# Moving the sum, the norm, the transpose and the split of x across the stage boundaries of an eight-stage transformer kernel

## The chip, the cores and the metric

The kernel runs on all 8 NeuronCores of one Trainium2 chip (two dies of four cores). Each core takes one of the 8 batch entries and works alone on it; no core waits for another. A core has five engines with queues of their own: TensorE (PE, with its weight loads shown as PEld), VectorE (DVE), ScalarE (ACT), GpSimd (POOL) and SyncE (SP, used here for DMA issues). The metric is the device time in microseconds of the slowest core.

## What is computed

x has 512 tokens of 128 numbers per core. It passes four layers, each an attention and a feed-forward part, and after each of the eight parts it is summed with the part's output and normed:

```python
x = L0_attn_x
x = _layernorm(x + _L0_attn_ref(x, ...), axis=-1)     # stage A0, causal softmax attention
x = _layernorm(x + _L0_ffn_ref(x, ...), axis=-1)      # M0, a shared and 12 gated experts, top 2
x = _layernorm(x + _L1_attn_ref(x, ...), axis=-1)     # L1 and F1, linear attention and GELU
x = _layernorm(x + _L1_ffn_ref(x, ...), axis=-1)      # T1, ternary weights
x = _layernorm(x + _L2_attn_ref(x, ...), axis=-1)     # A2, cross attention
x = _layernorm(x + _L2_ffn_ref(x, ...), axis=-1)      # M2, 8 experts and 4 pass-through, top 2
x = _layernorm(x + _L3_attn_ref(x, ...), axis=-1)     # A3
x = _layernorm(x + _L3_ffn_ref(x, ...), axis=-1)      # F3, a product with one matrix
```

`_layernorm` subtracts the mean and divides by the root of the variance plus 1e-5. `_L1_attn_ref` itself starts with a norm of x with a gain and an offset, so there two norms follow one another; after its attention it sums and norms again with a second gain and offset (the seam between the kernel's stages L1 and F1), and then come its GELU layer and the outer sum.

## The kernel before

The program is nine blocks in a row, one per stage: A0, M0, L1, F1, T1, A2, M2, A3, F3. Inside a block each engine runs a list of instructions written out by hand, and semaphores tie the lists together. At the end of a block all engines meet in a barrier; POOL gathers the signals and releases the others. The names in the profile start with the stage's letter (`A_`, `M_`, `L_`, `F_`, `T_`), and `g_` marks what lives through the whole program: `g_X` (x, tokens on the partitions, four tiles of 128 tokens), `g_X1`, `g_mv` (mean and variance) and `g_rstd` (one over the root).

What stands between the products of one stage and those of the next is called a seam here. Before the change it has two halves. The class `Post` closes a block: DVE sums the four tiles (L907 and its like), takes statistics of the four (L267), then combines them (L272), adds 1e-5 (L276), and POOL raises to the power -0.5 (L281). Then comes the barrier. The class `Load` (attention stages have it written out, L812 and L816) opens the next block: DVE norms the four tiles (L194), PE transposes them into one PSUM bank (L224), and DVE copies the transposed x out. Where the stage works with a high and a low half of each float, DVE makes first the high half (L244) and then the rest (L247) over all 512 tokens; where there is a gain and an offset, L239 applies them before. Only then does PE start on the products. ACT loads its function table at a block's start. POOL keeps a copy of x as the base of the next sum (L217, L617, L2045).

Three stages open in another way. L1 norms twice: the second factor comes from the first one (L192, L199, a second power on POOL at L212), and the second norm writes `xs` again (L206); POOL clears the tiles Q, S and VA right behind L212 (L1451 to L1454). F1 lets DVE take two sums of absolute weights for T1 (L1844) between the norm and L239, and PE adds them up (L1850) and makes a first matrix for F3 (L2009, L2010) ahead of its own products. T1 has PE make a product of small matrices for A3 (L411, L412) ahead of the transposes. A0, the first, "norms" the raw input with mean 0 and factor 1 (L318, L319, L812) so that it can share the code, while POOL clears three large tiles `g_Kone` (L606).

## Time and profile before

| | |
|---|---|
| median of 3 runs | 572.72 us (571.65 to 573.65) |
| the profiled execution, device time | 571.57 us |
| its span on the slowest core, first to last instruction | 570.2 us |
| spans of the eight cores | 564.8 to 570.2 us |
| PE busy | 461.6 us (81%) |
| DVE busy | 306.9 us (54%) |
| ACT busy | 228.7 us (40%) |
| POOL busy | 112.5 us (20%) |
| granted TensorE clock, mean of the slowest core | 0.889 of full |

PE is the busiest engine, but a busy PE is not PE at its peak, and the share is a mean over nine stages with different limits. For a change to the seams the view to read is the stretch from a stage's first sum to the next stage's first product. All rows are of the slowest core, core 5, and its execution of 571.57 us.

### The profile page before, as it was taken

The numbers are of one execution on the slowest core, as the hardware profiler recorded it, in microseconds if no ns is written. First come the engines' busy times: TensorE is split into PE (matmuls) and PEld (weight loads), VectorE is DVE, ScalarE is ACT, GpSimd is POOL, SyncE is SP. The second block draws the span as 40 slices with busy tenths as digits, with TensorE's granted clock in tenths as the row PEclk, the third lists the DMA queues.
The fourth block names the chain that finished last, engine by engine and source line by source line (L and its number), as shares of the span: only waits on it lengthen the run. The fifth ranks groups of instructions, "written<-read, shape, count | busy, mean of one in ns | idle before, by whom it ended". The sixth has DMA issues, their size and how long they took to land. (4 is left out here: it accounts for less than half of the span.)

```text
span 570.2 us, 9254 instructions; the slowest of 8 cores (564.8 to 570.2 us)
## 1 busy us (share of the span) xinstructions
PE 461.6 (81%) x2588; PEld 327.0 (57%) x2588; DVE 306.9 (54%) x739; ACT 228.7 (40%) x436; POOL 112.5 (20%) x129
## 2 busy tenths in 40 slices
PE   2989994899999559999956557799957969899952
PEld 0455652788888548999934343455426954545321
DVE  5266622455455565776172546988422444988313
ACT  0455561232222226554311305266732325466720
POOL 6162001633363120000011022800000013300002
PEclk9999996799999959999968687699995987899975
DMA  6000000512253020000033005000000000000000
GB/s 184 23 3 1 1 2 1 167 43 83 84 153 81 0 60 1 2 2 2 1 74 99 0 0 150 1 1 0 2 1 0 1 1 2 0 2 1 1 1 19
DMA packets 21986, 17.80 MB, mean 31 GB/s; under 512 B 5521, under 2 KB 18208, under 8 KB 21938
## 3 DMA queue, kind: packets, MB, share of 16 engines
q1 hardware_dynamic: 21074, 16.43, 10.4%
q10 hardware_dynamic: 864, 0.79, 0.5%
q8 instruction: 24, 0.39, 0.3%
q14 instruction: 24, 0.20, 0.1%
HBM read 16.94 MB, written 0.26 MB: 30 GB/s over the span
## 5 line engine op out<-in xcount | busy, mean ns | idle before, releaser
L865 DVE TENSOR_REDUCE A_negmax<-A_psR 128x1 fp32r<-128x512 f32 (+3 forms) x192 | 110.7, 618 | 30.6 <-PE A_psR L695 16.8
L589 ACT ACTIVATE A_PT<-A_psC 128x512 f32<-128x512 f32 (+3 forms) x192 | 95.2, 548 | 68.3 <-PE A_psC L721 45.2
L692 PE MATMUL A_psR<-g_Kone,A_Qop 128*128 128x512 f32 (+3 forms) x192 | 81.6, 445 | 7.1 <-DVE A_negmax L865 4.4
L721 PE MATMUL A_psC<-A_Qop,g_Kone 128*128 128x512 f32 (+3 forms) x192 | 75.2, 413 | 2.6 <-ACT A_PT L589 2.5
L692 PEld LDWEIGHTS A_psR<-g_Kone,A_Qop 128*128 128x128 f32 x192 | 38.2, 201 | 46.5 <-issue 43.6
L1342 DVE SCALAR_TENSOR_TENSOR M_act<-M_psa,gated_weights_M_b,M_gate 128x512 f32<-128x512 f32 x36 | 27.0, 751 | 40.7 <-PE M_psY L1190 38.4
L721 PEld LDWEIGHTS A_psC<-A_Qop,g_Kone 128*128 128x128 f32 x192 | 37.2, 197 | 19.8 <-issue 16.8
L737 PE MATMUL A_psO<-A_PT,A_VA 128*32 128x512 f32 (+3 forms) x384 | 46.0, 550 | 2.6 <-ACT A_PT L589 2.2
L1138 ACT ACTIVATE M_gate<-M_psg,gated_weights_M_b 128x512 f32<-128x512 f32 x36 | 24.8, 688 | 57.7 <-PE M_psg L160 57.7
L1190 PEld LDWEIGHTS M_psY<-gated_weights_M_W,M_act 128*128 128x128 f32 x288 | 37.2, 191 | 2.6
L1190 PE MATMUL M_psY<-gated_weights_M_W,M_act 128*128 128x128 f32 x288 | 37.4, 275 | 0.0
L281 POOL TENSOR_TENSOR g_rstd<-A_spread,g_minus_half 128x4 f32<-128x4 f32 x3 | 3.1, 1017 | 172.3 <-DVE A_spread L276 172.3
L625 POOL CAST g_Kone<-A_Kop 32x512 fp32r<-32x512 f32 x36 | 22.7, 630 | 42.4 <-ACT A_Kop L553 28.3
L1308 DVE SCALAR_TENSOR_TENSOR g_X<-M_psY,M_w,g_X 128x128 f32<-128x128 f32 x80 | 22.4, 343 | 12.7 <-PE M_psY L1190 12.5
L877 DVE RECIPROCAL A_rden<-A_psT 128x16 f32<-128x16 f32 x12 | 3.0, 252 | 42.3 <-PE A_psT L750 42.3
L993 POOL TENSOR_TENSOR gated_weights_M_W_low<-gated_weights_M_raw,gated_weights_M_W_high 128x768 fp32r<-128x768 f32 x12 | 22.0, 1835 | 1.7
L1683 DVE SCALAR_TENSOR_TENSOR L_Q<-L_ex,L_re 64x512 f32<-64x512 f32 x16 | 11.0, 685 | 14.6 <-ACT L_re L1614 14.3
L640 PE MATMUL A_psT<-g_ident,A_xs 128*128 128x128 f32 x12 | 3.7, 416 | 18.6 <-DVE A_xs L812 18.4
L1190 PEld LDWEIGHTS M_psY<-experts_weights_M_W,M_act 128*128 128x128 f32 x128 | 17.1, 200 | 1.4 <-issue 0.2
L281 POOL TENSOR_TENSOR g_rstd<-L_spread,g_minus_half 128x4 f32<-128x4 f32 x1 | 1.0, 1006 | 84.4 <-DVE L_spread L276 84.4
L1542 PE MATMUL L_psN<-L_VA,L_AT 128*128 128x65 f32 x128 | 17.1, 266 | 0.6 <-ACT L_S L1630 0.6
L1190 PE MATMUL M_psY<-experts_weights_M_W,M_act 128*128 128x128 f32 x128 | 17.3, 284 | 0.0
(414 smaller groups left out, 916.9 us busy)
## 6 DMA issues: line engine op xcount, KB each, us to landing
gated_weights_M_raw<-L_ffn_We SPq DMA_DIRECT2D x12, 384.0 KB, 4.6
gated_weights_M_W<-L_ffn_We SPq DMA_DIRECT2D x12, 192.0 KB, 5.1
A_raw_weights<-L_ffn_w SPq DMA_DIRECT2D x2, 512.0 KB, 5.7
experts_weights_M_W<-L_ffn_w SPq DMA_DIRECT2D x8, 128.0 KB, 5.1
M_raw_weights<-L_attn_Wq SPq DMA_DIRECT2D x1, 512.0 KB, 6.3
M_raw_weights<-L_attn_Wk SPq DMA_DIRECT2D x1, 512.0 KB, 7.0
M_raw_weights<-L_attn_Wv SPq DMA_DIRECT2D x1, 512.0 KB, 3.7
eed_forward_weights_L_Wo<-L_attn_Wo SPq DMA_DIRECT2D x1, 512.0 KB, 4.3
```

The lines of the kernel that those rows point to most:

```text
L589: act.activation(PT[k % 2][:, hh, 0:N], psC[n % BANKS][:, 0:N], ACT.Exp).then_inc(exped, 1)
L625: pool.tensor_copy(Kone[g][block(hh), hh, :], Kop[g][block(hh), :]).then_inc(keys_by_pool, 1)
L692: mm = pe.matmul(out[:, 0:N], Qop[g][:, tokens(u)], Kone[g][:, hh, 0:N], start=True, stop=not causal, skip_group_check=True)
L721: mm = pe.matmul(out[:, 0:N], Kone[g][:, hh, tokens(u)], Qop[g][:, lo:T], start=True, stop=not causal, skip_group_check=True)
L737: mm = pe.matmul(psO[block(hh), lo:T], VA[:, u, GH * g + hh, :], PT[k % 2][:, hh, 0:T - lo], start=(u == 0), stop=(u == NT - 1), tile_posi ...
L865: dve.tensor_reduce(negmax[g % 2][:, u, BLOCK * hh:BLOCK * hh + 1], psR[n % BANKS][:, 0:N], AX.X, ALU.max, negate=True).then_inc(maxed, 1)
L993: pool.tensor_tensor(low, raw, high.bitcast(F32), ALU.subtract).then_inc(self.cut_low, 1)
L1138: act.activation(gate[n % 2][:], psg[n % 2][:], ACT.Gelu, bias=bias)\
L1190: mm = pe.matmul(psY[x % 2][:, t, :], act_[n % RING][:, t * P:(t + 1) * P], weights.second(x)[:, c, :], start=(c == 0 and t == 0), stop=(c ...
L1308: last = dve.scalar_tensor_tensor(out=acc[:, t, :], in0=psY[x % 2][:, t, :], scalar=w[:, t, e:e + 1], in1=acc[:, t, :], op0=ALU.mult, op1= ...
L1342: dve.scalar_tensor_tensor(out=act_[n % RING][:], in0=psa[n % 2][:], scalar=bias, in1=gate[n % 2][:], op0=ALU.add, op1=ALU.mult)\
L1542: mm = pe.matmul(out, AT[r % 2][h][:, c, :], VA[:, c, 2 * r + h, :], start=(i == 0 and h == 0), stop=(c == 0), skip_group_check=True)
```

## The change

A class `Seam` takes the place of `Post` and `Load`. One object stands for one boundary; the block in front calls it as `leave`, the block behind as `entry`. Its semaphores and tiles (`xs`, the transposed x as `xT` and `whole`, two PSUM banks `psX`) are global now.

- The four tiles are worked as two halves of two. DVE mixes sums, statistics, aggregation and the added 1e-5 of the halves; POOL gets two powers of half the size (L247 of the new file).
- DVE norms in the block in front, PE transposes the first two tiles there (`turn(0)`), and ACT takes the high half of these 256 tokens there (`take(act, 0)`), except where there is a gain and an offset.
- The next block transposes the other two tiles; ACT takes their high half, and DVE makes only the low halves (or copies the second half where nothing is split).
- ACT loads the next stage's table at the end of the block in front.
- Where two norms follow (L1), POOL makes both factors in one power of four numbers, and only the twice-normed x is made and transposed; the once-normed x, the base of the sum, is made later by DVE (four L239 in the new file).
- In L1 POOL starts to clear Q, S and VA when x is ready, Q only in the halves that DVE doesn't write.
- In F1 the sums of weights stand behind the whole taking of x; in T1 PE's small product stands behind the transposes.
- In A0 PE transposes the input itself; there is no "norm" and no wait for DVE.
- In F3 the output leaves in two halves, and the norm is written to `xs`.

```diff
-class Load:
-class Post:
+class Seam:
+    def vector(self, dve, add):
...
+        for t in (0, 1):
+            add(t).then_inc(G.summed, 1)
+        stats(0)
+        stats(1)
+        add(2).then_inc(G.summed, 1)
+        aggregate(0)
+        add(3).then_inc(G.summed, 1)
+        widen(0)
+        stats(2)
+        stats(3)
+        aggregate(1)
+        widen(1)
+        for i in range(2):
+            dve.wait_ge(G.rooted, self.passed_halves + i + 1)
+            for t in self.tiles(i):
+                self.norm(dve, G.xs[:, t, :], t, int(self.again)).then_inc(G.normed, 1)
...
+    def pool(self, pool):
+        G, n = self.G, 2 if self.again else 1
+        for i in range(2):
+            pool.wait_ge(G.widened, self.passed_halves + i + 1)
+            pool.tensor_tensor(G.rstd[:, self.half(i), 0:n], G.spread[:, self.half(i), 0:n],
+                               G.minus_half[:, self.half(i), 0:n], ALU.pow).then_inc(G.rooted, 1)
...
+    def turn(self, pe, i):
+        for t in self.tiles(i):
+            if self.number:
+                pe.wait_ge(G.normed, self.passed_tiles + t + 1)
+            mm = pe.transpose(G.psX[i][:, (t - 2 * i) * P:(t - 2 * i + 1) * P], (G.xs if self.number else G.X)[:, t, :], G.ident[:])
+        mm.then_inc(G.turned, 1)
...
+    def take_vector(self, dve):
+        if not self.split:
+            for i in (1,) if self.number else (0, 1):
+                dve.wait_ge(G.turned, self.entered + i + 1)
+                dve.tensor_copy(self.placed(G.whole, i), self.turned(i)).then_inc(G.x_ready, 1)
+            return
+        if self.affine:
+            for i in range(2):
+                dve.wait_ge(G.turned, self.entered + i + 1)
+                dve.tensor_scalar(self.placed(G.whole, i), self.turned(i), gain[:, 0:1], offset[:, 0:1],
+                                  ALU.mult, ALU.add).then_inc(G.x_affine, 1)
+        for i in range(2):
+            dve.wait_ge(G.x_taken, self.cut_before + i + 1)
+            source = self.placed(G.whole, i) if self.affine else self.turned(i)
+            dve.tensor_tensor(self.placed(G.xT.low, i), source, self.placed(G.xT.high, i).bitcast(F32), ALU.subtract)\
+               .then_inc(G.x_ready, 1)
...
             def _(dve):
-                load.tokens(dve)
+                entry.take_vector(dve)
                 ternary.sizes(dve)
                 fourier.vector(dve, psM, 0)
-                load.vector(dve)
                 fourier.vector(dve, psM, 1)
...
             def _(pe):
+                entry.take_tensor(pe)
                 lora.fold_rank(pe, psF)
-                load.tensor(pe)
```

The first place is the queue of DVE between the stages A0 and M0. Before, from the last sums to the first product's partner (the two branches are the barrier):

```order
L907 TENSOR_TENSOR g_X<-A_psC,g_X 128x128 x3
L267 BN_STATS A_stats<-g_X 128x6 [waits A0_summed] x4
L272 BN_AGGR g_mv<-A_stats 128x2 [waits A0_stat]
L272 BN_AGGR g_mv<-A_stats 128x2 x3
L276 TENSOR_SCALAR A_spread<-g_mv 128x4 [waits A0_aggregated]
L508 UNCONDITIONAL_BRANCH
L1226 UNCONDITIONAL_BRANCH [waits barrier_Pool_Activation_PE_DVE_SP_release]
L194 TENSOR_SCALAR M_xs<-g_X,g_mv,g_rstd 128x128 x4
L244 CAST M_xT_high<-M_psX 128x512 [waits M0_turned]
L247 TENSOR_TENSOR M_xT_low<-M_psX,M_xT_high 128x512 [waits M0_x_high_ready]
```

Now, the same queue from the second half's statistics on:

```order
L213 TENSOR_SCALAR g_spread<-g_mv 128x2 [waits g_aggregated]
L200 BN_STATS g_stats<-g_X 128x6 [waits g_summed] x2
L207 BN_AGGR g_mv<-g_stats 128x2 [waits g_stated]
L207 BN_AGGR g_mv<-g_stats 128x2
L213 TENSOR_SCALAR g_spread<-g_mv 128x2 [waits g_aggregated]
L239 TENSOR_SCALAR g_xs<-g_X,g_mv,g_rstd 128x128 [waits g_rooted]
L239 TENSOR_SCALAR g_xs<-g_X,g_mv,g_rstd 128x128
L239 TENSOR_SCALAR g_xs<-g_X,g_mv,g_rstd 128x128 [waits g_rooted]
L239 TENSOR_SCALAR g_xs<-g_X,g_mv,g_rstd 128x128
L543 UNCONDITIONAL_BRANCH
L1257 UNCONDITIONAL_BRANCH [waits barrier_Pool_Activation_PE_DVE_SP_release]
L307 TENSOR_TENSOR g_xT_low<-g_psX,g_xT_high 128x256 [waits g_x_taken] x2
```

The four norms now stand ahead of the barrier and behind two waits for POOL, and behind the barrier DVE has only the two low halves.

The second place is DVE at the start of F1. `T_ones`, `T_size` are what T1's sums of weights need. Before:

```order
L194 TENSOR_SCALAR F_xs<-g_X,g_mv,g_rstd 128x128 x4
L1840 MEMSET feed_forward_weights_T_ones 128x128
L1844 TENSOR_REDUCE feed_forward_weights_T_size<-feed_forward_weights_T_Wfc 128x1 [waits g_T1_weights_in]
L1844 TENSOR_REDUCE feed_forward_weights_T_size<-feed_forward_weights_T_Wp 128x1
L2016 TENSOR_SCALAR late_weights_F_minus_cos<-late_weights_F_cos 128x128 [waits g_F3_weights_in]
L239 TENSOR_SCALAR F_xT_whole<-F_psX,feed_forward_weights_L_gain,eed_forward_weights_L_offset 128x512 [waits F1_turned]
```

Now:

```order
L301 TENSOR_SCALAR g_xT_whole<-g_psX,feed_forward_weights_L_gain,eed_forward_weights_L_offset 128x256 [waits g_x_turned] x2
L307 TENSOR_TENSOR g_xT_low<-g_xT_whole,g_xT_high 128x256 [waits g_x_taken] x2
L1874 MEMSET feed_forward_weights_T_ones 128x128
L1878 TENSOR_REDUCE feed_forward_weights_T_size<-feed_forward_weights_T_Wfc 128x1 [waits g_T1_weights_in]
L1878 TENSOR_REDUCE feed_forward_weights_T_size<-feed_forward_weights_T_Wp 128x1
```

The two reductions moved from ahead of the taking of x to behind it.

The third place is PE at the start of F1, now; in the version before its order is the same, with all four transposes in the first row:

```order
L256 MATMUL g_psX<-g_ident,g_xs 128x128 [waits g_normed] x2
L1884 MATMUL F_psS<-feed_forward_weights_T_size,feed_forward_weights_T_ones 128x2 [waits g_T1_sized]
L2042 MATMUL F_psM<-late_weights_F_cos,late_weights_F_Wr 128x128 [waits g_F3_weights_in,g_F3_kept]
L2043 MATMUL F_psM<-late_weights_F_sin,late_weights_F_Wi 128x128
L158 MATMUL F_psH<-g_xT_low,eed_forward_weights_F_W_high 128x512 [waits g_L1_parted,g_x_ready]
```

The product that waits for `T_size` stands ahead of the first product with x, as it did before.

## Rows read from the trace of the kernel before

**Rows 1.** Windows: start:end and length, busy PE, PEld, DVE, ACT, POOL, clock, DMA.
```profile
94.19:101.77 7.58, 1.21 (x4) 0.76 (x5) 4.71 (x19) 1.28 (x1) 1.77 (x3) 0.50 0.00 0
193.57:207.41 13.84, 1.27 (x4) 0.70 (x5) 10.46 (x26) 1.28 (x1) 6.30 (x12) 0.65 0.25 62
285.52:295.22 9.70, 2.84 (x10) 2.11 (x11) 7.69 (x26) 1.28 (x1) 2.27 (x2) 0.72 0.20 31
306.20:315.91 9.71, 3.52 (x9) 1.91 (x9) 4.97 (x20) 1.28 (x1) 1.63 (x2) 0.71 0.06 22
336.07:343.48 7.41, 1.14 (x4) 0.60 (x5) 4.51 (x18) 1.28 (x1) 4.45 (x6) 0.83 0.01 1
424.52:432.20 7.68, 1.22 (x4) 0.76 (x5) 4.71 (x19) 1.28 (x1) 1.77 (x3) 0.62 0.01 2
464.88:472.55 7.67, 1.27 (x5) 0.65 (x5) 4.75 (x18) 1.28 (x1) 4.45 (x6) 0.66 0.00 0
553.80:560.48 6.68, 1.22 (x4) 0.76 (x5) 4.02 (x18) 0.00 (x0) 2.28 (x2) 0.50 0.00 0
562.70:567.69 4.99, 0.00 (x0) 0.00 (x0) 3.33 (x17) 0.00 (x0) 1.02 (x1) 0.50 0.01 2
```

**Rows 2.** Timeline, seam A0 to M0: start, length, engine, line, operation, [idle before].
```profile
94.19 0.89 DVE L907 TENSOR_TENSOR g_X<-A_psC,g_X 128x128 f32<-128x128 f32 x4 [4.43 <-PE A_psC L803]
94.99 0.86 DVE L267 BATCH_NORM_STATS2 A_stats<-g_X 128x6 f32<-128x128 f32 x4
...
96.84 1.02 POOL L281 TENSOR_TENSOR g_rstd<-A_spread,g_minus_half 128x4 f32<-128x4 f32 x1 [50.78 <-DVE A_spread L276]
...
98.22 1.11 DVE L194 TENSOR_SCALAR M_xs<-g_X,g_mv,g_rstd 128x128 f32<-128x128 f32 x4 [1.52 <-PEq L508]
...
98.71 1.21 PE L224 MATMUL M_psX<-g_ident,M_xs 128*128 128x128 f32 x4 [4.63 <-DVE M_xs L194]
...
100.83 0.69 DVE L247 TENSOR_TENSOR M_xT_low<-M_psX,M_xT_high 128x512 fp32r<-128x512 f32 x1
```

**Rows 3.** Groups by form: line, operation, count, busy us, mean ns.
```profile
L865 DVE TENSOR_REDUCE A_negmax<-A_psR 128x1 fp32r<-128x256 f32 x16 | 6.6, 423 | 4.5 <-PE A_psR L695 4.2
...
L589 ACT ACTIVATE A_PT<-A_psC 128x256 f32<-128x256 f32 x16 | 5.9, 384 | 6.8 <-PE A_psC L724 6.5
```

**Rows 4.** Timeline of the seam M0 to L1 and of L1's start.
```profile
198.23 0.85 DVE L194 TENSOR_SCALAR L_xs<-g_X,g_mv,g_rstd 128x128 f32<-128x128 f32 x3
198.47 1.01 POOL L212 TENSOR_TENSOR L_rstd<-L_rstd,g_minus_half 128x4 f32<-128x4 f32 x1 [1.00 <-DVE L_rstd L199]
...
199.42 2.85 POOL L1451 MEMSET L_Q<- 128x512 f32 x6
199.58 4.46 DVE L206 TENSOR_SCALAR L_xs<-L_xs,L_rstd 128x128 f32<-128x128 f32 x4 [0.50 <-POOL L_rstd L212]
...
218.72 1.95 PE L1475 MATMUL L_psA<-L_Q,L_K 128*128 128x128 f32 x16
```

**Rows 5.** Timeline of the start of F1.
```profile
292.23 0.66 DVE L1844 TENSOR_REDUCE d_forward_weights_T_size<-eed_forward_weights_T_Wp 128x1 f32<-128x512 f32 x1
...
293.04 0.56 PE L1850 MATMUL F_psS<-d_forward_weights_T_size,d_forward_weights_T_ones 128*128 128x2 f32 x2 [0.82 <-DVE d_forward_weights_T_size L1844]
```

**Rows 6.** Timeline of the start of T1.
```profile
310.65 2.04 PE L411 MATMUL T_psF<-late_weights_lora_Bq,late_weights_lora_A 16*128 16x512 f32 x2 [4.63 <-PEq L1757]
```

**Rows 7.** Timeline of the start of A0.
```profile
5.03 3.94 DVE L812 TENSOR_SCALAR A_xs<-g_X,g_mv,g_rstd 128x128 f32<-128x128 f32 x4 [1.64 <-DMA g_X<-L_attn_x]
...
9.81 1.07 DVE L816 COPY A_xT<-A_psT 128x512 f32<-128x512 f32 x1 [0.84 <-PE A_psT L640]
...
11.69 2.04 PE L650 MATMUL A_psC<-A_xT,early_weights_decay_Wk 128*128 128x512 f32 x2 [1.98 <-DVE arly_weights_decay_kbias L453]
```

**Rows 8.** Windows behind the first product of M0 and of M2, columns as in rows 1.
```profile
101.77:105.50 3.73, 3.73 (x9) 2.96 (x10) 0.00 (x0) 0.69 (x1) 0.24 (x1) 0.50 0.72 181
432.20:443.30 11.10, 11.10 (x36) 9.65 (x37) 2.23 (x21) 3.08 (x6) 0.00 (x0) 0.50 0.00 0
```

450 lines of the change are left out of this document (217 added, 233 removed).

## The prediction, made before the changed kernel ran

> **What bounds the kernel now.** First the busy shares in the table: PE 81%, no other engine over 54%. A change that takes no product away can then gain only where PE stands still. So I read, one window each, the eight stretches from a stage's first sum to the next stage's first product with x [rows 1]. There PE is busy for 1.1 to 3.5 us out of 6.7 to 13.8, and most of that is the four transposes. The eight add up to 70.3 us, 12% of the span. A ninth window, 4.99 us, runs from the last sum to the issue of the output. In all of them DVE is the busiest engine (3.3 to 10.5 us), but the chain changes hands all the time.
>
> The timeline of the seam A0 to M0 shows the chain [rows 2]. With the first sum at 0: the power starts at 2.65 on POOL and ends at 3.67; DVE norms at 4.03, so the barrier costs 0.36 behind POOL's end; the first transpose is at 4.52, the last ends at 5.73; two passes of DVE over 512 tokens, 0.69 each, end at 7.33; the first product is at 7.58. A handover between engines costs 0.10 to 0.25. Nothing else is waited for: it is one serial chain, and what leaves it shortens the kernel, as the next stage's first product waits for its end.
>
> **The plain seams.** The new tail, with the same durations: a sum every 0.20 (0.89 for four), a statistic every 0.21 (0.86 for four) [rows 2]. The first half's two sums, two statistics, aggregation and added 1e-5, with a third sum and a fourth in the gaps, release the first power at about 1.7; the second half's chain releases the second at 2.8. How long a power of two numbers takes no row shows. Powers of four took 1.02 and 1.01 [rows 2, 4]. Its ends are 0.5 (the price is per number) and 1.02 (it is per instruction); I take 0.8, between them, since nothing decides. The last norm then ends at 4.1 to 4.5. This time DVE or ACT is last to reach the barrier, and POOL must gather before it releases: 0.45 instead of 0.36, my estimate. So the next block starts at 4.55 to 4.95, I take 4.75, where before it started at 4.03 with the norms still to do.
>
> ACT's share of the first half lies beside this. The first two transposes end near 3.8 and ACT needs about 0.4 for 256 columns (384 ns, nearest row: an exponential out of PSUM [rows 3]), so it is done when the last norm is. Its table load, 1.28 and ACT's only work in seven of the windows [rows 1], goes in front of that, into time when ACT has nothing to do; without this cover it would cost 1.28 a seam.
>
> Behind the barrier stand two transposes (0.15 and half of 1.21, with the handover 0.1), ACT on 256 columns (0.38 and 0.1), DVE's low half (0.42 for 256 columns [rows 3], and 0.1), and 0.22 to PE: 2.05. First product at 6.8 where the high and low halves are made. Before: 7.58 for M0 and 7.68 for M2 [rows 1], gains 0.8 and 0.9. Where nothing is split, one pass of DVE replaces ACT and DVE: A2 6.5 against 7.41, A3 6.6 against 7.67 (the tokens change places there, and the pass over 512 took 1.07 [rows 7], so 0.55 to 0.6 for half), F3 6.3 against 6.68. Gains 0.9, 1.1 and 0.4. At the very end the norm stands at 4.3 instead of 4.91, and half of the output has left already: 0.6. Sum of the six: 4.7.
>
> **M0 to L1.** This one took 13.84 [rows 1], for two reasons. The second factor needed a second power (L212, 1.01), and the second norm (L206) took 4.46 for four tiles where the first did three in 0.85, because POOL was clearing six tiles of Q meanwhile [rows 4]. Now one power of four numbers makes both factors, the second norm is gone, and the clearing starts only when x is ready. The power is of full size here, so the block starts at 5.05. Then: transposes 0.9, gain and offset on half 0.65, ACT 0.6, DVE's low half 0.6, PE 0.22, in all 8.05. Gain 5.8. The once-normed x is made later by four norms of DVE, next to the clearing on POOL. By rows 4 the norms can be held until POOL is done: up to 4.5 us behind x. That delays the first features, but the first product that needs them (L1475) starts at 218.72 [rows 4], 11.3 behind the first product at 207.41, since eight products of V lie between; so I cost it at nothing. With that cover gone it would cost up to the 4.5.
>
> The row of L206 is one instruction after another that waits for clears. The Trainium skill, "SBUF — State Buffer", section "Who interferes with whom", says the same as a rule: whoever starts first, DVE in its two-port mode or GpSimd, holds the shared ports for the whole instruction and the other blocks. By that rule the norms of the first half would also block behind the second power; that is the first rival below.
>
> **L1 to F1.** Here the new order costs. Before, T1's two sums of weights ran on DVE while PE transposed, and PE started on them at 293.04, 7.52 behind the first sum [rows 5]. Now they stand behind all of DVE's taking of x. x is ready at 4.75 + 0.9 + 0.45 + 0.5 + 0.5 = about 7.2; then the clear and two reductions, 0.66 each at most [rows 5], end at 8.5; PE starts on them at 8.65. From there to the first product PE needs about 1.35 at the slow clock, so 10.0 against 9.70. x waits ready for 2.7 us behind PE's queue. Loss 0.3; its ends are -0.3 (the reductions overlap) and 0.8.
>
> **F1 to T1.** Before, PE's small product for A3 (2.04 and two more, 2.4 in all [rows 6]) stood ahead of the transposes, and all of x came behind it. Now the transposes are first and end at 5.6; the product runs to 8.0 while ACT and DVE finish x at 6.7. First product at 8.0 against 9.71: gain 1.7. PE's queue is again what ends last.
>
> **The start of A0.** The first product is at 11.69, after norms that took 3.94 because POOL was clearing `g_Kone` [rows 7]. Now PE transposes as soon as x and the identity have landed (x at 5.0, the start of L812) and DVE copies two halves out of PSUM. But the scaling of Wq, which the first product also waits for, is again DVE work between SBUF tiles, so it can't be done before POOL's clears end, about 8.9 (the end of L812). From the copy's end at 10.88 to the product it took 0.81. I expect 9.7: gain 2.0. The lower end is 0.7, if POOL's own addition of the bias (some 1.3) gets in first; the upper end is 2.5.
>
> **Sum.** 4.7 + 5.8 - 0.3 + 1.7 + 2.0 = 13.9 us. The profiled execution of 571.57 goes to 557.7; the median, 1.15 higher, from 572.72 to 558.8. SP clears fewer semaphores at a block's start and so issues its loads earlier; no row here shows PE waiting for those, so nothing is counted.
>
> **Rivals.**
> (1) DVE's first norms and POOL's second power start within 0.2 of one another, and DVE waits. For it: L206 and L812. Against it: three L194 ran in 0.85, their usual pace, beside the power L212 [rows 4]. Price: norms at 3.9 to 5.0 instead of 2.7 to 4.3, some 0.5 at each of nine places, 4.7 in all: 563.5.
> (2) Halving saves nothing: with twice the handovers the plain seams and the end stay as they are, and only L1, T1 and A0 gain, less F1's loss: 9.2 us, 563.5. For it: behind the barrier the new chain has four handovers for half the work. Against it: before, the norms, four transposes and two full passes all stand behind the barrier.
> (3) TensorE's clock, to the slow side. All seams end at a granted 0.50, which is 1.2 GHz. M0 had its 2.4 GHz back 3.73 us after the first product; M2 ran 11.10 us at 0.50 [rows 8]. The difference of 7.4 us costs half, 3.7. If the new grouping of transposes and small products lets four more starts run like M2's, 14.8 are lost and the kernel takes 573.6, slower than before; it decides from four. Against it: the order of products behind each first one is not changed.
> (4) The same to the fast side: M2's start runs like M0's, 3.7 less, 555.1.
> That the seams don't get shorter at all would need the barrier to grow by over a microsecond; I see nothing for it.
>
> **The numbers.** Forecast, 558.8 within 2 us either way (the power's size gives 1.8, A0 1.3): 0.66. Rival 1 0.09, rival 2 0.10, rival 4 0.08, one more slow start (562.5) 0.03, rival 3 in full 0.02, no effect 0.02. The range 555.0 to 564.0 takes in the first four. A measurement can tell about 0.3%, 1.7 us, from no change: faster by more than that 0.96, within it 0.02, slower 0.02.
>
> **What would show it.** The seam to L1 at about 8 us and no second power there; T1 at 8.0 with the transposes first; F1 at 10.0 with DVE's reductions as what PE waited for; M0 and M2 at 6.8; ACT's half copies under 0.45 and the table loads outside the windows; powers of two numbers between 0.5 and 1.0; A0's first product at 9.7. I am wrong if the barrier's release comes more than 0.7 behind the last norm, if norms stretch beside POOL's power, or if the granted clock stays at 0.50 for longer behind the first products.

## The result: 1.2% faster, where 2.4% was forecast

The changed kernel takes 566.25 us (median of 20 runs, 564.08 to 574.74), the one before 574.94 beside it (20 runs, 570.23 to 584.73). Both medians include runs in which some cores were granted a lower clock; the ratio leaves those out: **0.9882, 95% interval 0.9862 to 0.9903**, some 6.8 us. Forecast were 13.9 us, a time of 558.8 and a range of 555.0 to 564.0. The sign was right, the size was half, and the time lies outside the range.

The profiled execution took 564.48 us, its slowest core (1) spans 562.8; before it was 571.57 and 570.2. These are the windows that answer to [rows 1] and, in the last line, to the end; columns as there. They run to the weight load of the first product, which starts 0.03 us ahead of it (0.06 in F1), where rows 1 run to the product.

```profile
93.12:100.36 7.24, 1.36 (x4) 0.67 (x5) 4.58 (x20) 0.77 (x2) 2.09 (x4) 0.50 0.00 1
193.57:202.23 8.66, 1.22 (x4) 0.58 (x4) 6.86 (x25) 1.33 (x2) 2.10 (x2) 0.77 0.12 31
281.40:291.33 9.93, 2.57 (x10) 1.91 (x11) 6.99 (x26) 0.83 (x2) 2.67 (x3) 0.61 0.17 30
302.88:311.19 8.31, 3.57 (x9) 1.74 (x9) 4.58 (x20) 0.77 (x2) 2.02 (x3) 0.78 0.06 17
333.30:340.02 6.72, 1.22 (x4) 0.59 (x5) 4.35 (x19) 0.62 (x1) 3.21 (x6) 0.86 0.01 1
421.14:428.13 6.99, 1.36 (x4) 0.67 (x5) 4.59 (x20) 0.77 (x2) 2.09 (x4) 0.67 0.01 2
459.48:466.30 6.82, 1.22 (x4) 0.59 (x4) 4.51 (x19) 0.62 (x1) 3.19 (x6) 0.87 0.00 0
547.50:553.97 6.47, 1.43 (x4) 0.73 (x5) 4.16 (x19) 0.38 (x1) 2.67 (x3) 0.50 0.02 4
556.22:560.70 4.48, 0.00 (x0) 0.00 (x0) 3.74 (x18) 0.00 (x0) 1.40 (x2) 0.50 0.01 5
```

Every window but F1's is shorter, and the table loads have left the seams (ACT is busy 0.38 to 1.33 there instead of 1.28 for a load alone). But the eight add up to 61.1 (61.4 up to the product) instead of 70.3, and what is shorter in them does not all reach the end. The next table takes both from all eight cores, since cores differ: mean lengths in us, where a stage runs from its first product with x (its weight load, in both kernels) to its first sum.

| | before | after | gain | forecast |
|---|---|---|---|---|
| start to A0's first product | 11.87 | 11.08 | 0.8 | 2.0 |
| A0 to M0 | 7.55 | 7.24 | 0.3 | 0.8 |
| M0 to L1 | 13.18 | 8.66 | 4.5 | 5.8 |
| L1 to F1 | 9.67 | 9.90 | -0.2 | -0.3 |
| F1 to T1 | 9.65 | 8.33 | 1.3 | 1.7 |
| T1 to A2 | 7.38 | 6.72 | 0.7 | 0.9 |
| A2 to M2 | 7.65 | 6.99 | 0.7 | 0.9 |
| M2 to A3 | 7.63 | 6.81 | 0.8 | 1.1 |
| A3 to F3 | 6.65 | 6.47 | 0.2 | 0.4 |
| last sum to the last instruction | 7.52 | 6.59 | 0.9 | 0.6 |
| sum of these | 88.8 | 78.8 | 10.0 | 13.9 |
| sum of the nine stages | 478.7 | 481.4 | -2.7 | 0 |
| mean span | 567.5 | 560.3 | 7.2 | |

So there are two losses: 3.9 in the seams' own sizes, and 2.7 in the stages, where nothing was to change. Of the stages T1 grew most (20.38 to 21.93 in the mean), then M0 and L1 (0.6 each), A0 (0.5) and F1 (11.10 to 11.56); M2 fell by 0.6. Half a microsecond in A0 is no more than chance: over the versions below without extra products its mean lay anywhere from 80.9 to 82.2.

The timeline of the seam A0 to M0 after, beside [rows 2] (start, length, engine, line, operation, idle before):

```profile
93.12 0.49 DVE L937 TENSOR_TENSOR g_X<-A_psC,g_X 128x128 f32<-128x128 f32 x2 [4.41 <-PE A_psC L839]
93.96 0.48 DVE L200 BATCH_NORM_STATS2 g_stats<-g_X 128x6 f32<-128x128 f32 x2 [0.36 <-DVE g_X L937]
...
95.31 0.71 POOL L247 TENSOR_TENSOR g_rstd<-g_spread,g_minus_half 128x2 f32<-128x2 f32 x1 [52.87 <-DVE g_spread L213]
95.87 0.25 DVE L207 BATCH_NORM_AGGREGATE g_mv<-g_stats 128x2 f32<-128x6 f32 x2 [0.20 <-DVE g_stats L200]
...
96.54 0.69 POOL L247 TENSOR_TENSOR g_rstd<-g_spread,g_minus_half 128x2 f32<-128x2 f32 x1 [0.52 <-DVE g_spread L213]
...
97.34 0.60 DVE L239 TENSOR_SCALAR g_xs<-g_X,g_mv,g_rstd 128x128 f32<-128x128 f32 x2 [0.40 <-POOL g_rstd L247]
97.62 0.38 ACT L280 ACTIVATE g_xT_high<-g_psX 128x256 fp32r<-128x256 f32 x1 [5.61 <-PE g_psX L256]
...
98.47 0.66 PE L256 MATMUL g_psX<-g_ident,g_xs 128*128 128x128 f32 x2 [0.94 <-PEq L543]
```

With the first sum at 0, the powers start at 2.19 and 3.42, the last norm ends at 4.82 and ACT's copy at 4.88; PE starts in the next block at 5.35. Forecast were 1.7, 2.8, 4.1 to 4.5, and 4.75. The late part is DVE's chain: interleaved with the sums, it stands idle for 0.36 and 0.20 until its own results are there. From 5.35 to the first product it is 1.89, where 2.05 was forecast.

And this is where a stage got longer. T1's last product, before and after:

```profile
332.08 3.81 PE L1945 MATMUL T_psY<-eed_forward_weights_T_Wp,T_hT 128*128 128x128 f32 x32 [1.07 <-DVE T_hT L1977]
```
```profile
327.48 5.65 PE L1980 MATMUL T_psY<-eed_forward_weights_T_Wp,T_hT 128*128 128x128 f32 x32 [1.07 <-DVE T_hT L2012]
```

The same 32 products take 1.84 longer. The version before had this too, on one core of eight, core 3:

```profile
331.22 5.03 PE L1945 MATMUL T_psY<-eed_forward_weights_T_Wp,T_hT 128*128 128x128 f32 x31 [1.07 <-DVE T_hT L1977]
```

T1 took 21.58 there and 20.11 to 20.22 on the other seven; PE worked in it at the granted 0.50 (1.2 GHz) for 12.1 us, and for 8.0 to 8.5 on the others. So a T1 of over 21 us needs nothing that the change brought. In the changed kernel, the stretch from 321.10 to 331.30 around these products, and those behind the first products of M0 and L1 (columns as in rows 1; to be compared with [rows 8]):

```profile
100.39:106.10 5.71, 5.71 (x15) 4.56 (x16) 0.75 (x1) 0.84 (x2) 2.65 (x2) 0.50 0.86 216
202.26:208.50 6.24, 6.24 (x15) 4.89 (x16) 3.93 (x8) 3.37 (x6) 4.16 (x9) 0.50 0.39 95
321.10:331.30 10.20, 7.70 (x34) 6.85 (x35) 3.24 (x4) 2.36 (x3) 0.00 (x0) 0.50 0.00 0
```

PE works through all 5.71 us behind M0's first product at the granted 0.50, where before it did so for 3.73. That made the clock the first suspect for the 2.7. But these are the slowest core of each profile; in the mean over all cores PE's time at 0.50 rose by only 0.3 in M0, but by 4.7 in T1.

### The profile page after: what moved, and what is told of

Read it like the earlier page. It is cut to its first block and busy times, and to the rows that moved or that the text cites. A ratio compares the mean times of both kernels' runs of the same rounds, so it can differ in the third digit from the quotient of the medians.

```text
span 562.8 us, 9259 instructions; the slowest of 8 cores (556.4 to 562.8 us)
## 1 busy us (share of the span) xinstructions
PE 465.3 (83%) x2588; PEld 329.0 (58%) x2588; DVE 301.2 (54%) x745; ACT 235.1 (42%) x449; POOL 114.8 (20%) x136
## 3 DMA queue, kind: packets, MB, share of 16 engines
q1 hardware_dynamic: 21218, 16.43, 11.2%
## 5 line engine op out<-in xcount | busy, mean ns | idle before, releaser
L896 DVE TENSOR_REDUCE A_negmax<-A_psR 128x1 fp32r<-128x512 f32 (+3 forms) x192 | 111.0, 619 | 32.7 <-PE A_psR L731 18.8
L247 POOL TENSOR_TENSOR g_rstd<-g_spread,g_minus_half 128x2 f32<-128x2 f32 (+1 forms) x18 | 13.3, 738 | 345.2 <-DVE g_spread L213 326.9
L757 PE MATMUL A_psC<-A_Qop,g_Kone 128*128 128x512 f32 (+3 forms) x192 | 77.0, 422 | 2.6 <-ACT A_PT L624 2.5
L773 PE MATMUL g_psX<-A_PT,A_VA 128*32 128x512 f32 (+3 forms) x384 | 46.0, 550 | 2.6 <-ACT A_PT L624 2.2
L256 PE MATMUL g_psX<-g_ident,g_xs 128*128 128x128 f32 x32 | 10.4, 405 | 37.8 <-DVE g_xs L239 29.3
L256 PEld LDWEIGHTS g_psX<-g_ident,g_xs 128*128 128x128 f32 x32 | 5.1, 171 | 41.9 <-issue 41.0
L908 DVE RECIPROCAL A_rden<-g_psX 128x16 f32<-128x16 f32 x12 | 3.0, 253 | 42.0 <-PE g_psX L786 42.0
L1019 POOL CAST gated_weights_M_W_high<-gated_weights_M_raw 128x768 fp32r<-128x768 f32 x12 | 9.9, 825 | 36.2 <-DMA gated_weights_M_raw<-L_ffn_We 36.2
L158 PE MATMUL M_psa<-g_xT_low,gated_weights_M_W_high 128*128 128x512 f32 x36 | 17.3, 480 | 0.0
```

The source lines that it names most:

```text
L158: pe.matmul(out, left[0], right[1], start=start, stop=False, skip_group_check=True)
L757: mm = pe.matmul(out[:, 0:N], Kone[g][:, hh, tokens(u)], Qop[g][:, lo:T], start=True, stop=not causal, skip_group_check=True)
L773: mm = pe.matmul(psO[block(hh), lo:T], VA[:, u, GH * g + hh, :], PT[k % 2][:, hh, 0:T - lo], start=(u == 0), stop=(u == NT - 1), tile_posi ...
L896: dve.tensor_reduce(negmax[g % 2][:, u, BLOCK * hh:BLOCK * hh + 1], psR[n % BANKS][:, 0:N], AX.X, ALU.max, negate=True).then_inc(maxed, 1)
```

## Experiments

Times are medians, ratios those to the version before. "Changed kernel" is the one predicted. Theories at the outset: the seams are short of the forecast by DVE's and ACT's chain ahead of the barrier; the stages are longer by TensorE's clock. Rivals: halving or the move ahead of the barrier does not work as such; the change slows the stages in itself.

**1. The order of the tail.**

```diff
-        for t in (0, 1):
-            add(t).then_inc(G.summed, 1)
-        stats(0)
-        stats(1)
-        add(2).then_inc(G.summed, 1)
-        aggregate(0)
-        add(3).then_inc(G.summed, 1)
-        widen(0)
-        stats(2)
-        stats(3)
-        aggregate(1)
-        widen(1)
+        for t in range(NT):
+            add(t).then_inc(G.summed, 1)
+        stats(0)
+        stats(1)
+        stats(2)
+        aggregate(0)
+        stats(3)
+        widen(0)
+        aggregate(1)
+        widen(1)
```

> DVE's tail in another order: all four sums, then three statistics, the first half's aggregation, the fourth statistic, and so on; the two half powers stay. In the changed kernel the second half's power starts 3.42 us behind the first sum (seam A0 to M0), where the version before started its one power at 2.65 and where I had forecast 2.8. Theory 1 (the interleaved order leaves gaps on DVE, which waits for its own results): the second power now starts at 2.75 to 2.95, the last norm ends about 0.5 earlier, and the nine seams give 4 to 5 us: profiled seam A0 to M0 6.7 to 6.8 instead of 7.24, the kernel some 561 against 565 to 566. Theory 2 (the second power stands behind the first on POOL, so its start can't move by more than 0.1 to 0.2): seams stay within 0.2, the kernel within 1.5 us of the changed one.

It took 564.17, ratio 0.9846 (0.9804 to 0.9887). The seams changed both ways: M0 7.04 (from 7.24), T1 8.05 (8.33), but A2 6.85 (6.72), M2 7.14 (6.99), A3 7.07 (6.81); their sum is 79.1 against 78.8. Theory 2 has it, nearly (T1 moved by 0.28 where it allowed 0.2), but for a reason that it did not name. The timeline of A0 to M0, core 0:

```profile
93.72 0.88 DVE L935 TENSOR_TENSOR g_X<-A_psC,g_X 128x128 f32<-128x128 f32 x4 [4.43 <-PE A_psC L837]
...
95.91 1.45 POOL L245 TENSOR_TENSOR g_rstd<-g_spread,g_minus_half 128x2 f32<-128x2 f32 x2 [51.72 <-DVE g_spread L213]
...
96.73 1.35 DVE L237 TENSOR_SCALAR g_xs<-g_X,g_mv,g_rstd 128x128 f32<-128x128 f32 x4 [0.31 <-POOL g_rstd L245]
...
98.02 0.38 ACT L278 ACTIVATE g_xT_high<-g_psX 128x256 fp32r<-128x256 f32 x1 [5.40 <-PE g_psX L254]
...
98.86 0.66 PE L254 MATMUL g_psX<-g_ident,g_xs 128*128 128x128 f32 x2 [0.94 <-PEq L541]
```

The two powers now run back to back and end at 3.64 instead of 4.11, and the last norm ends at 4.36, 0.46 earlier. But ACT's copy ends at 4.68, and PE starts behind the barrier at 5.14, the usual 0.46 later. ACT is then the last to reach the barrier; experiment 7 tests whether it is what the barrier waits for.

**2. One power, no halving of the statistics.** Sums, statistics, aggregations, one power of all numbers, four norms; transposes and taking stay in halves.

```diff
-        for i in range(2):
...
-            pool.wait_ge(G.widened, self.passed_halves + i + 1)
-            pool.tensor_tensor(G.rstd[:, self.half(i), 0:n], G.spread[:, self.half(i), 0:n],
-                               G.minus_half[:, self.half(i), 0:n], ALU.pow).then_inc(G.rooted, 1)
+        pool.wait_ge(G.widened, self.passed_halves + 2)
+        pool.tensor_tensor(G.rstd[:, :, 0:n], G.spread[:, :, 0:n], G.minus_half[:, :, 0:n], ALU.pow)\
+            .then_inc(G.rooted, 2)
```

> As the changed kernel, but the tail is whole again: four sums, four statistics, four aggregations, one power of all four numbers, four norms ahead of the barrier; only the transposes and the taking of x stay in halves. If the halving of the statistics and of the power is worth nothing (its second half ends as late as the whole did), the last norm ends at about 4.9 behind the first sum against 4.82, the seams are within 0.2 of the changed kernel's and the kernel within 1.5 us of it. If halving is worth what the prediction gave it (0.8 at M0 and M2), the seams are 0.5 to 0.8 longer and the kernel 5 to 7 us slower than the changed one.

570.45, ratio 0.9958 (0.9931 to 0.9986). The seams sum to 85.1: M0 7.68, M2 7.78 and A3 7.86 are even 0.1 to 0.2 longer than in the version before. Without A0's start, which moves with the loads (11.08 and 11.76), they are 5.6 us longer. So halving (with the interleaved tail that came with it) is worth 5.6 us in the seams, and without it the work ahead of the barrier gains nothing at the plain ones. The stages sum to 1.7 less (479.7), and the kernel is 4.2 us slower than the changed one, where the second expectation gave 5 to 7. The timeline of A0 to M0, core 2, first sum at 93.00:

```profile
95.53 1.02 POOL L241 TENSOR_TENSOR g_rstd<-g_spread,g_minus_half 128x4 f32<-128x4 f32 x1 [50.57 <-DVE g_spread L213]
...
97.15 0.70 PE L250 MATMUL g_psX<-g_ident,g_xs 128*128 128x128 f32 x2 [4.25 <-DVE g_xs L235]
97.95 0.38 ACT L274 ACTIVATE g_xT_high<-g_psX 128x256 fp32r<-128x256 f32 x1 [6.05 <-PE g_psX L250]
```

The first transposes start at 4.15 instead of 3.71, and it is this chain, through ACT's copy (ends at 5.33), that is last at the barrier. The first expectation failed.

**3. Norms, first transposes and first copy behind the barrier.** The powers stay in front; the consumers of the norms in the next block get waits of their own.

```diff
     def take_vector(self, dve):
         G = self.G
+        if self.number:
+            self.norms(dve)
...
     def take_tensor(self, pe):
+        if self.number:
+            self.turn(pe, 0)
         self.turn(pe, 1)
```

> As the changed kernel, powers in halves in the block in front, but the norms, the first two transposes and the first half's copy stand behind the barrier, in the next block. Theory 1 (begun in front, the work runs while POOL still makes the second power, and so costs the path little): with the second power's end at 4.11 and the barrier at 4.5, norms then end at 5.7, the second pair of transposes at 6.3, ACT and DVE at 7.3, first product of M0 at 7.5 against 7.24; all seams 0.3 to 0.5 longer, the kernel 3 to 4 us slower than the changed one. Theory 2 (the move ahead of the barrier is the change's main gain at the plain seams): seams 0.9 or more longer, the kernel 8 us slower.

566.29, ratio 0.9885 (0.9842 to 0.9927): the time of the changed kernel, though the mean span of the profiled run is 2.1 longer (562.4 and 560.3). The seams were indeed longer, by what theory 1 says: M0 7.48, M2 7.23, A3 7.20, F3 6.64 (0.2 to 0.4 each), A2 7.41 (0.7) and F1 11.12 (1.2); without A0's start they sum to 71.2, 3.5 more. But the stages sum to 479.1 instead of 481.4, T1 to 20.45 instead of 21.93. Two thirds of what the seams lose came back in the stages. Theory 2, with seams longer by 0.9 or more, fits F1 alone: at the plain seams the work ahead of the barrier is worth 0.2 to 0.7.

**4. Small extra products on PE at the seams.** They multiply constants, are never read, and stand where PE waits.

```diff
+    def fill(self, pe, n, out=None):
+        out = self.G.psX[1][:, 2 * P:4 * P] if out is None else out
+        side = self.G.masks[:] if len(out.shape) == 3 else self.G.masks[:].rearrange("p a b -> p (a b)")
+        for _ in range(n):
+            pe.matmul(out, self.G.identb[:], side, start=True, stop=True, skip_group_check=True)
...
     def tensor(self, pe):
+        self.fill(pe, 28)
         self.turn(pe, 0)
+        self.fill(pe, 5)
```

> As the changed kernel, with small extra products on PE (128x256, their results never read) wherever PE waits at a seam: ahead of the first transposes, between the two pairs, behind the second pair, in the tails of the attention stages and in T1 ahead of its transposes and of its last product. It tests what TensorE's clock costs. Profiled, the changed kernel is at a granted 0.50 for about 128 us in all, and M0, L1, F1, T1, A2, M2 and A3 begin with 5.7, 6.2, 2.5, 6.5, 5.0, 9.0 and 5.0 us of it; T1's last product took 5.65 us where before it took 3.81. Theory 1 (the clock falls because PE stands still at the seams): the clock stays at 1.0 over most seams, T1 from its first product to its first sum goes from 22.1 back to about 20.2, M2 and M0 each lose 3 us, and the kernel takes 540 to 550. Theory 2 (the small products can't keep the clock, or hold up the first transposes and the barrier): the kernel takes 566 to 575 and the clock's stretches stay.

Profiled 547.75; the other three runs took 556.05 to 556.52, each with two cores at a mean clock of 0.92 (experiments 8, 12, 13 and 14 return to that). In the profiled run every core's mean clock was 0.96 to 0.98, against 0.89 to 0.90 in the changed kernel. The stages sum to 465.5 instead of 481.4. Here are L1, T1 and M2 in it (core 6), and T1 and M2 of the changed kernel:

```profile
203.53:280.11 76.58, 74.05 (x556) 68.48 (x557) 44.15 (x100) 41.53 (x105) 4.19 (x9) 1.00 0.03 9
309.22:327.95 18.73, 16.11 (x110) 13.03 (x110) 10.03 (x26) 6.49 (x9) 1.01 (x1) 0.91 0.00 1
421.36:448.55 27.19, 27.16 (x192) 25.02 (x193) 11.78 (x55) 10.94 (x18) 0.00 (x0) 1.00 0.01 2
```
```profile
311.19:333.30 22.11, 16.96 (x71) 13.39 (x70) 10.41 (x26) 6.60 (x9) 1.01 (x1) 0.62 0.00 0
428.13:459.48 31.35, 31.15 (x188) 28.15 (x188) 11.78 (x55) 10.94 (x18) 0.00 (x0) 0.86 0.00 1
```

The same products of M2 take 27.2 us at 2.4 GHz and 31.3 with a part at 1.2. Theory 1 holds, with its size. F1 is the exception: it got longer, 12.7 in the mean instead of 11.56 (four cores 13.0 to 14.1, the others 11.5), and on those four PE worked in it at 0.50 for 5.6 to 6.8 us.

**5. The extra products in T1 alone.**

```diff
                 lora.fold_weights(pe, psF)
+                leave.fill(pe, 28)
...
+                leave.fill(pe, 7, psH[0][:, 0:2 * P])
                 copied.wait(pe)
```

> As the changed kernel, with small extra products (128x256, never read) only in T1: 28 ahead of its transposes, 7 ahead of its last product, where PE waits 3.69 and 1.07 us. T1 from first product to first sum took 20.2 us before the change and 21.7 to 22.1 in the changed kernel, with the output product at 5.65 us instead of 3.81. If TensorE's clock is the whole cause (it was at 0.50 over the start of that product), the stretch takes 18.7 to 20.2 us on all cores, the product 3.8, and the kernel becomes 2 to 3 us faster than the changed one. If something in the change itself slows T1 (its weights, its table load), it stays at about 22.

562.53, ratio 0.9789 (0.9739 to 0.9839). T1 takes 19.23 to 19.24 us on all eight cores, and its last product 3.81 again (timeline of PE, core 2):

```profile
318.03 3.22 PE L254 MATMUL g_psX<-g_masks,g_identb 128*128 128x256 bf16 x28
...
326.12 3.81 PE L1988 MATMUL T_psY<-eed_forward_weights_T_Wp,T_hT 128*128 128x128 f32 x32 [0.30 <-DVE T_hT L2020]
```

So T1 was slow by the clock, and not by its weights or its table load. The stages sum to 3.3 less than in the changed kernel, and the mean span, with A0's start 1.0 later, to 558.2 against 560.3.

**6. Two places: F1's reductions and A0's addition of the bias.**

```diff
-                entry.take_vector(dve)
                 ternary.sizes(dve)
+                entry.take_vector(dve)
...
                         pool.wait_ge(G.turned, 2)
+                        pool.wait_ge(wts.made, wts.all_made)
```

> As the changed kernel, with two things put elsewhere, each read in its own place. In F1, DVE's clear and two reductions for T1's weights stand again ahead of the taking of x. If they are what PE waited for there (changed kernel: first product with x at 9.93, PE idle 3.11 before the sums of weights), PE gets them at about 7.0 and the seam takes 8.8 to 9.0; and F1 from first product to first sum goes from 11.56 back to about 11.1, as the later small products no longer wait for DVE. If x then is what comes last, 9.3 to 9.9. In A0, POOL adds the output's bias only once DVE has made the weights' biases (changed kernel: that DVE instruction took 1.23 us beside POOL's addition, where its neighbours take 0.21). If POOL blocked it, the first product moves from 10.46 to 9.4 to 9.5 on the cores whose loads have landed by then; otherwise nothing. Together 2 to 2.5 us faster than the changed kernel.

564.75, ratio 0.9833 (0.9780 to 0.9885), and a mean span of 560.4 against 560.3: the 2 to 2.5 us expected of both places together are not there. F1's seam takes 9.19 instead of 9.90. The timeline (core 4, first sum at 279.29) shows what PE waited for then:

```profile
285.62 0.56 PE L1885 MATMUL F_psS<-d_forward_weights_T_size,d_forward_weights_T_ones 128*128 128x2 f32 x2 [0.85 <-DVE d_forward_weights_T_size L1879]
...
287.70 0.77 PE L2043 MATMUL F_psM<-late_weights_F_cos,late_weights_F_Wr 128*128 128x128 f32 x2 [1.52 <-DVE late_weights_F_minus_cos L2050]
```

The sums of weights are there at 6.33 instead of 8.72, but PE then stands 1.52 for the next small product, whose input `minus_cos` DVE still makes behind all of x. The reductions were the wait; the same order had a second one behind it. And F1 itself stays at 11.56: that expectation failed. In the changed kernel (and here) PE waits inside F1, too:

```profile
296.25 0.28 DVE L2054 TENSOR_SCALAR late_weights_F_nUi<-F_psM 128x128 f32<-128x128 f32 x1
296.68 0.46 PE L2042 MATMUL F_psM<-late_weights_F_cos,late_weights_F_Ur 128*128 128x128 f32 x2 [1.41 <-DVE late_weights_F_nUi L2054]
```

DVE's chain for T1's signs, with this instruction behind it, ends there 5.14 behind F1's first product; before the change it ended at 4.44, and there PE did not wait. It is DVE's chain, started later against PE, that sets these 0.45.

In A0, DVE's instruction is back at 0.22 on every core. Before this edit each core had one DVE instruction of 1.23 to 1.53 beside POOL's 1.26 (rows of core 1 of the changed kernel):

```profile
8.96 1.26 POOL L655 TENSOR_TENSOR g_X<-g_X,early_weights_decay_bo 128x512 f32<-128x512 f32 x1 [0.27 <-POOL g_Kone L642]
9.01 1.23 DVE L490 TENSOR_SCALAR arly_weights_decay_kbias<-early_weights_decay_kb,early_weights_decay_one 128x4 f32<-128x4 f32 x1
```

The first product comes at 9.45 on the core where DVE could begin to scale the weights at 8.12, but at 12.10 on the one where their loads let it begin at 11.18; the mean, 10.96, is hardly below 11.08. Yet POOL did block: from the start of that scaling to the first product it is 1.0 in the mean of the cores now, and was 2.05. The scaling itself began at 9.99 instead of 9.06, as its loads landed later in this run, and that hides it.

**7. The new order, and ACT's copy behind the barrier.**

```diff
     def scalar(self, act):
         if self.table is not None:
             act.preload_act_table(self.table)
-        if not self.affine:
-            self.take(act, 0)
...
     def take_scalar(self, act):
-        if self.affine:
+        if self.number:
             self.take(act, 0)
```

> The tail in the order of the first experiment (all sums first), and ACT's copy of the first half of x moved from ahead of the barrier to behind it; the transposes of the first half stay in front. In the first experiment the last norm ended at 4.36 instead of 4.82, but ACT's copy ended at 4.68 and the next block's PE started at 5.14. If the barrier waited for ACT there, it now opens at 4.7 to 4.8, ACT copies while PE transposes the second half, and the seams are 0.3 to 0.5 shorter than in the first experiment: M0 6.6 to 6.75 (changed kernel 7.24), A2 6.3 to 6.4 (6.72); the kernel 4 us faster than the changed one. If the barrier's own cost is what grew, the seams stay where they were in the first experiment or get 0.3 longer.

564.36, ratio 0.9829 (0.9765 to 0.9893). The seams: M0 6.73, T1 7.85, A2 6.34, M2 6.82, A3 6.67, F3 6.25, 0.1 to 0.5 shorter than in the changed kernel; L1, where ACT had copied nothing ahead of the barrier, 8.76. That confirms that the barrier had waited for ACT. But while the seams sum to 76.6, 2.2 less, the stages sum to 482.5, 1.1 more, and the mean span falls only from 560.3 to 559.2. The 4 us expected of the kernel were some 2.

**8. All together, with the extra products of experiment 4.**

The edits are those of experiments 4, 6 and 7, nothing new.

> All of it together: the tail's order and ACT's copy behind the barrier, the two places of F1 and A0, and the small products of the fourth experiment at all seams. If the parts add up, the seams give 4 to 5 us more than with the small products alone (profiled 547.8), so a profiled run of 542 to 544, and runs as high as 552 where the fourth experiment had 556. If the small products already hide what the places give (PE is busy with them until the first transposes), it stays at 546 to 548.

553.83, ratio 0.9636 (0.9583 to 0.9688), four runs of 552.15 to 557.91, all with some cores at a lower clock. In the profiled one, cores 0, 1, 4 and 5 span 536.1 to 541.2, the others 551.4 to 556.4. L1 on core 0 and on core 6:

```profile
196.63:273.24 76.61, 74.05 (x556) 68.48 (x557) 44.17 (x100) 41.57 (x105) 4.19 (x9) 1.00 0.04 9
```
```profile
200.98:286.74 85.76, 84.10 (x557) 79.70 (x556) 43.75 (x97) 41.96 (x105) 3.36 (x8) 0.82 0.03 8
```

That is a third value of the granted clock, 0.81, held by cores 2, 3, 6 and 7 from about 205 us on, and it costs 9 us in L1 alone. On the undisturbed cores the parts add up: their mean is 538.4 against 542.4 in experiment 4.

**9. The extra products in the version before.** The deciding one for the clock.

```diff
 class Load:
...
     def tensor(self, pe):
+        fill(pe, self.G, 4, self.psX[:, 0:2 * P])
...
                 mm.then_inc(projected.sem, 1)
+                fill(pe, G, 26, psH[0][:, 0:2 * P])
```

> The version before the change, with the same kind of small extra products (128x256, never read) where its PE waits at the seams, in the attention tails and in T1. The kernels so far show a pattern, means over eight cores: the shorter the seams, the longer the stretches between them (before 88.8 and 478.7; the changed kernel 78.8 and 481.4; the seventh experiment 76.6 and 482.5). Theory 1 (the clock's stretch at 0.50 lasts as long in either kernel, so a shorter seam leaves more of it to the products): with the clock held at 1.0 in both, the stretches between seams are alike, about 465, and nearly the whole seam difference remains: this kernel takes 9 to 11 us more than the changed kernel with the small products (profiled mean span 542.5 on its cores), so a mean span of 552. Theory 2 (the change itself slows the stages): the difference stays at about 7 us, and the stages of this kernel are 2 to 3 us shorter than the changed kernel's with small products.

559.17, ratio 0.9776 (0.9732 to 0.9820). The stages sum to 464.8, to 465.5 with the change (experiment 4): with the clock held up in both they are alike in the sum, though not one by one (F1 is 11.5 here and 12.7 there, A3 78.5 and 77.3). Nor was the clock held quite alike: it stood at 0.50 for 47 us here and for 30 there, with PE at work in the stages for 28 and 23 of them. The seams sum to 88.0 against 76.9, and the mean spans are 552.7 and 542.4: with the clock held, the change is worth 10.3 us, without it 7.2. Theory 2, by which the stages here would be 2 to 3 us shorter and the whole difference 7, is out; theory 1 stands.

**10. The extra products with zeros.** Experiment 8, its extra products being zeros by zeros.

```diff
-            pe.matmul(out, self.G.identb[:], side, start=True, stop=True, skip_group_check=True)
+            pe.matmul(out, self.G.zeros[:, 0, :], side, start=True, stop=True, skip_group_check=True)
```

> As the eighth experiment (all together), but the small extra products multiply zeros by zeros. In the eighth, four cores (2, 3, 6 and 7) ran at a granted 0.81 from about 205 to 364 us, and L1 took 85.6 us there against 76.6 on the others. If what the extra products draw brings that on, it comes less often and more runs lie at 538 to 546. If it is that all cores work at the same time, or if zeros can't keep the clock up, it is as before: 552 to 556, or clocks at 0.50 at the seams and 560.

544.38 (544.06 to 545.87), ratio **0.9510** (0.9486 to 0.9533), and no core below 0.96. It looked as if the data decided. The last three speak against it.

**11. Experiment 8 without extra products.**

> The seventh experiment (order of the tail, ACT's copy behind the barrier) and the sixth's two places in F1 and A0, with no extra products. By the seams' lengths it should gain 0.7 in F1 and 0 to 1 in A0 over the seventh (seam sum about 75.5 against 78.8 in the changed kernel). By the pattern of seams and stages a third of that is given back by TensorE's clock: 563 to 564. If nothing is given back, 561 to 562.

561.61, ratio 0.9797 (0.9771 to 0.9823): the best version here that adds no work. Its seams sum to 76.0 and its stages to 480.9. By the time it is the second expectation: compared with experiment 7 nothing was given back here, the seams 0.6 shorter and the stages 1.6 as well.

**12. The changed kernel with zeros at the places of experiment 4, nothing else.**

> The changed kernel with small extra products of zeros by zeros at the places of the fourth experiment, and nothing else altered. The tenth (order of the tail, ACT's copy behind the barrier, the two places, and zeros) took 544.4. If TensorE's clock accounts for all that the zeros bring, the sum of the stretches between the seams is about 465 on the mean of the cores, as in the fourth, ninth and tenth, the seams sum to about 77 against 74.2, and the kernel takes 547 to 548, with no run near 556. If the granted 0.81 that four cores showed in the eighth comes back, some runs lie at 555.

555.00, ratio 0.9686 (0.9659 to 0.9713). All eight runs were at 553 or above, and in each two to six cores were below 0.94, mostly at 0.92, in the slowest (598.62) four of them at 0.80 to 0.83. So the ratio, like that of experiment 8, is one of runs with some cores held. Zeros do not prevent it. Experiments 4, 8 and 12 ran on one chip, 9, 10 and 11 on another, which had gone unheeded in comparing 8 with 10.

**13 and 14. Data and zeros on the same chip.** The kernels of experiments 8 and 10 once more, unaltered.

> The eighth experiment's kernel once more, beside the tenth's on one chip. The eighth (products of data) had some cores at a mean granted clock of 0.92 in all four runs, and 552 to 558 us; the tenth (zeros), on another chip, had none and 544 to 546; the twelfth (zeros), on the eighth's chip, had them again. If the chip decides, this kernel and the zeros' one agree within 1 us here, be it at 544 or at 553. If the data decide, this one lies some 8 to 10 us above the other.

> The tenth experiment's kernel once more, on the same chip as the one above. If the chip decides: the same time as the one above within 1 us. If the data decide: 544 to 546 in all runs, while the one above takes 552 to 558.

With data 544.41, ratio **0.9502** (0.9479 to 0.9525), none of six runs with a core below 0.96; with zeros 546.08, ratio 0.9496 (0.9470 to 0.9523), two of eight runs with two cores at 0.92. This was a third chip. The ratios agree, and the operands do not decide: data ran undisturbed where zeros did not. This version is the fastest here, and where some cores were held at a lower clock in every run (experiment 8) it was still 3.6% faster than before.

## Why the prediction missed, step by step

**TensorE's clock, put at nothing in the sum, was the step that took the time out of its range.** The sum carries each seam's gain to the end whole; the clock appears only as rival 3, whole starts that turn slow, deciding from four. Measured is something gradual. On the slowest core the mean granted clock stayed where it was (0.889 before, 0.888 after); over all eight it rose a little, from 0.892 to 0.897, so 1.2 GHz was granted for 115.3 us instead of 122.7. But that fell less than the seams did, and more of it lay over products. Inside the stages PE worked at 0.50 for 66.7 us instead of 60.0 (mean of the cores, from the clock and PE's rows of the two traces), in T1 for 13.5 instead of 8.8. At half the clock that costs 3.3 us by this estimate, and the stages grew by 2.7. What such a stretch costs is seen within the version before: M2 took 29.1 on core 3, with 3.4 us of it at 0.50, and 32.7 on the slowest core, with 11.2.

Of 10.0 us gained in the seams 2.7 went back, 0.45 of it in F1 by DVE (below) and the rest by the clock; experiment 5 shows it for T1 and experiment 9 for the sum. From version to version the share is loose. Seams and stages are 88.8 and 478.7 before, 85.1 and 479.7 in experiment 2, 83.2 and 479.1 in 3, 79.1 and 480.5 in 1, 78.8 and 481.4 in the changed kernel, 78.1 and 482.3 in 6, 76.6 and 482.5 in 7, but 76.0 and 480.9 in 11. Why the clock falls where it does in each kernel, so that T1 took 20.4 in experiments 2 and 3 but 21.9 in the changed kernel, stays open.

**The plain tail was sized too short.** It and the seams around it cost 3.9, which alone would have left the time at 562.7, within the range. Three figures of it: the second power was to start at 2.8 and started at 3.42 (DVE waiting for its own sums and statistics, which I had put back to back); ACT's copy was held to be done in time, and was as late as the last norm (4.88 and 4.82), and the barrier waits for it; so the next block started at 5.35 and not at 4.75. The rest held: a power of two numbers took 0.70 (0.8 taken), the release 0.47 behind the last arrival (0.45), and the part behind the barrier 1.89 (2.05). The six places give 3.6 instead of 4.7. Rival 2, that halving saves nothing, is refuted by experiment 2.

**Rival 1 did not occur.** Two norms took 0.60 next to the second power, and in experiment 1 four of them ended 0.72 behind the end of the two powers. So beside POOL's power the block that the prediction drew from the rule of the Trainium skill ("SBUF — State Buffer", "Who interferes with whom") did not come. The rule showed itself elsewhere, in A0, where DVE's instruction of 128x4 stood for 1.23 us beside POOL's addition of 1.26.

**M0 to L1, 5.8 forecast, 4.5 measured.** The mechanism was right in the main: no second round behind the first factor, and the clears out of the norms' way. But it is not one power, as the text of the prediction has it. POOL makes one for each half, both of four numbers, back to back:

```profile
195.63 1.01 POOL L247 TENSOR_TENSOR g_rstd<-g_spread,g_minus_half 128x4 f32<-128x4 f32 x1 [18.07 <-DVE g_spread L215]
...
196.86 1.09 POOL L247 TENSOR_TENSOR g_rstd<-g_spread,g_minus_half 128x4 f32<-128x4 f32 x1 [0.22 <-DVE g_spread L215]
```

They end at 4.38 behind the first sum, where the plain seam's end at 4.11. (Its terms also add up to 8.02 and not to 8.05.) Half of the miss is the tail again: the seam took 8.66 instead of 8.05, as its block started at 5.56 and not at 5.05. The other half is that I took one core for all. L206 on two cores before the change (DVE's busy time in it):

```profile
core 5: us, DVE busy (x), PEclk, DMA share, GB/s
196.00:206.00 10.00, 4.46 (x4) 0.58 0.34 85
...
core 6: us, DVE busy (x), PEclk, DMA share, GB/s
196.00:206.00 10.00, 1.58 (x4) 0.65 0.30 83
```

On cores 3 and 6 the norms got in between POOL's clears, where on core 5 two of them stood until the last clear had ended; the seam took 11.29 instead of 13.82: a trial for nothing, by which the blocking was worth 2.5 of it. The kept norms were hidden, as forecast.

**L1 to F1** was right in its seam (-0.2 for -0.3), but it ended there too early: DVE's chain for the signs is queued behind the same instructions and cost 0.45 more within F1. **F1 to T1** was right in kind (PE's product is what ends last) and 0.4 too high. **A0's start** came out at its lower end, 0.8, for the reason given there (POOL's addition gets in first, worth 1.0 by experiment 6), and one not seen: with the norms gone, the landing of the weights decides, and in experiment 6 that differed by 3 us between cores. That it hit the lower end so closely is luck. **The end** gave 0.9 instead of 0.6.

The range was too narrow for one more reason: seven terms shared one tail, so one wrong time in it moved them all to the same side; they were not independent errors.

## What to carry to other kernels

Where the trace shows TensorE at 1.2 GHz around the pauses, a shorter pause need not reach the end whole. Here a quarter of it went back into the stages behind, and between two versions it could be nothing (experiments 7 and 11) or two thirds (the changed kernel and 3). So compare the lengths of the stages too, over all cores, and try a few unread products in the pauses (561.6 to 544.4 us between experiments 11 and 10, more than the whole change). Work that is pulled ahead of a barrier lengthens what the barrier waits for: find for each engine when it arrives, and pull ahead only what is not the last. And read a blocked instruction on all cores, since which engine gets in first can differ from one to the next.
